# Perceiver layer on one core: projecting gate and up twice in the quantized feed-forward, and folding squares on GpSimd in the first 20 steps of cross-attention

## The diff under test

In the feed-forward each projection is made twice. The first time VectorE takes only its maximum, from PSUM, and nothing is stored; the second time ScalarE evicts it with the scale and the rounding constant in one instruction. ScalarE takes the constant off again and makes the sigmoid; VectorE does the rest; GpSimd does nothing. Most work is in 6 pieces of 1,024 columns instead of 12 of 512. The scales of gate and up aren't multiplied in but carried to where they are used. The feed-forward's weights are transposed in self-attention, ahead of its last step. In the steps 0 to 19 of cross-attention GpSimd adds the halves of each head's squares, and VectorE's sum is over 32 columns instead of 64.

```diff
+            def fold_squares(n, c):
+                by_head = squares[0:rows_of(c), :].rearrange("p (h d) -> p h d", d=HD)
+                pool.wait_ge(squared.sem, squared.ended(n + KEYS_AHEAD))
+                low, high = by_head[:, :, 0:HD // 2], by_head[:, :, HD // 2:HD]
+                pool.tensor_tensor(low, low, high, ALU.add).then_inc(halved, 1)
...
                 if on.low:
                     split_lo(n + LOW_AHEAD, at_step(p, c, LOW_AHEAD)[1])
+                if on.keys and no_values(p, c):
+                    fold_squares(n, at_step(p, c, KEYS_AHEAD)[1])
...
+                width = HD // 2 if folded else HD
+                dve.tensor_reduce(ssq[0:r, c * H:(c + 1) * H],
+                                  squares[0:r, :].rearrange("p (h d) -> p h d", d=HD)[:, :, 0:width],
                                   AX_X, ALU.add).then_inc(summed.sem, 1)
...
 # self-attention, after step TILES - 2, on TensorE and on ScalarE:
+                if i == TILES - 2:
+                    turn_ffn_weights()
...
+                if i == TILES - 2:
+                    save_ffn_weights()
...
 # feed-forward, ScalarE:
+            def evict_rounded(i, to, j):
+                act.wait_ge(projected, j + 1)
+                act.activation(to, bank[j % RB][:, :], ACT.Identity, bias=shift[:, 0:1],
+                               scale=peak[:, i, 1:2]).then_inc(evicted, 1)
+            def make_whole(tensor, cols, done):
+                act.activation(tensor[:, cols], tensor[:, cols], ACT.Identity, bias=shift[:, 1:2]).then_inc(done, 1)
...
+            act.wait_ge(scale_ready, GATE + 1)
+            for m in range(PIECES):
+                for a in range(2):
+                    evict_rounded(GATE, gate[:, chunk(*of_piece(m, a))], gate2_job(m, a))
+                act.wait_ge(evicted, 2 * m + 2)
+                make_whole(gate, piece(m), gate_whole)
+                act.wait_ge(gate_whole, m + 1)
+                act.activation(sig[:, piece(m)], gate[:, piece(m)], ACT.Sigmoid, scale=peak[:, GATE, 2:3]).then_inc(sig_ready, 1)
+            act.wait_ge(scale_ready, UP + 1)
+            for m in range(PIECES):
+                for a in range(2):
+                    evict_rounded(UP, up[:, chunk(*of_piece(m, a))], up2_job(m, a))
+                act.wait_ge(evicted, N + 2 * m + 2)
+                make_whole(up, piece(m), up_whole)
+                if m >= EARLY_UP:
+                    round_silu(m)
             for n in range(N):
+                act.wait_ge(o_rounded, n + 1)
+                make_whole(gate, nth(n), o_whole)
...
 # VectorE, after the gate scale:
+            for m in range(EARLY_UP):
+                up_maximum(m, 0)
+                up_maximum(m, 1)
+                round_sig(m)
+                up_maximum(m, 2)
+                silu(m)
+                up_maximum(m, 3)
+                silu_maximum(m)
...
+            for m in range(EARLY_UP, PIECES):
+                round_sig(m)
+                if m == EARLY_UP:
+                    peak_of_all(UP)
+                silu(m)
+                if m == EARLY_UP:
+                    scale_of(UP)
+                silu_maximum(m)
+            dve.wait_ge(silu_seen, PIECES)
+            find_scale(SILU, parts[:, SILU, 0:PIECES], per=peak[:, GATE, 2:3])
...
+            for m in range(PIECES + 2):
+                if m < EARLY_UP:
+                    round_silu(m)
+                if 1 <= m <= PIECES:
+                    product(m - 1)
+                if m >= 2:
+                    o_maximum(m - 2)
...
+            for q in range(Q):
+                dve.wait_ge(down_ps, q + 1)
+                part = slice(q * HALF, (q + 1) * HALF)
+                dve.scalar_tensor_tensor(out=res[:, part], in0=bank[q][:, :], scalar=peak[:, O, 2:3], in1=x2[:, part],
+                                         op0=ALU.mult, op1=ALU.add).then_inc(res_ready, 1)
...
 # TensorE, after the first gate projections and the gate scale:
+            for m in range(EARLY_UP):
+                gate2(m)
+                for r in range(UP_PER):
+                    n = UP_PER * m + r
+                    project(up1_job(m, r), KI + n % KI, n // KI)
+            for m in range(EARLY_UP, PIECES):
+                gate2(m)
+            global_peak(UP)
+            for m in range(PIECES):
+                for a in range(2):
+                    k, q = of_piece(m, a)
+                    project(up2_job(m, a), KI + k, q)
```

More of the change, by code:

```diff
@@ L131, in ending, with no_values @@
     return isinstance(p, int) and p == B + 1
+def no_values(p, c):
+    return isinstance(p, int) and 0 <= p * NC + c < NC + LAG
 class On:
@@ L1310, in step, with save_ffn_weights @@
                         act.activation(w["v2"][t % 2][:, half(k)], four[k][:, :], ACT.Copy).then_inc(v_saved, 1)
+            def save_ffn_weights():
+                act.wait_ge(ffn_w_turned, 1)
+                act.activation(wT[:, 0:HALF], work[0][:, :], ACT.Copy).then_inc(ffn_w_saved, 1)
+                act.wait_ge(ffn_w_turned, 2)
+                act.activation(wT[:, HALF:2 * FF], work[1][:, 0:2 * FF - HALF], ACT.Copy).then_inc(ffn_w_saved, 1)
+                act.wait_ge(ffn_w_turned, 3)
+                act.activation(wdT[:, :], sc[0][:, 0:FF], ACT.Copy).then_inc(ffn_w_saved, 1)
             act.preload_act_table_set(EXP_LN)
@@ L1499, in score, with turn_ffn_weights @@
                                 last.then_inc(scored, 1)
+            def turn_ffn_weights():
+                pe.wait_ge(ffn_w_ready, 3)
+                pe.wait_ge(v_saved, 4 * TILES)
+                pe.wait_ge(masked, 2 * TILES)
+                for bank, first, count in ((work[0], 0, 4), (work[1], 4, 2), (sc[0], 6, 3)):
+                    for g in range(count):
+                        last = pe.transpose(bank[:, g * P:(g + 1) * P], ffn_w[:, (first + g) * P:(first + g + 1) * P], ident[:, :])
+                    last.then_inc(ffn_w_turned, 1)
             def step(i):
@@ L1519, in _, with ffn @@
                 step(i)
-def ffn(nc, sem, ident, arena, x2, z, z_peak, w, out):
+                if i == TILES - 2:
+                    turn_ffn_weights()
+            pe.wait_ge(ffn_w_saved, 3)
+def ffn(nc, sem, ident, arena, x2, z, z_peak, wT, wdT, out):
     KI = FF // P
@@ L1531, in ffn @@
     N = KI * Q
-    RB = 6
+    PIECES = N // 2
+    RB = 5
+    EARLY_UP = PIECES // 2
     with ExitStack() as ctx:
@@ L1542, in ffn @@
         sig = arena[:, 2 * KI * TOK:3 * KI * TOK]
+        zT = arena[:, 3 * KI * TOK:(3 * KI + 1) * TOK]
+        res = arena[:, (3 * KI + 1) * TOK:(3 * KI + 2) * TOK]
         ones = sb("f_ones", [1, P])
@@ L1545, in ffn @@
         peak = sb("f_peak", [P, 5, 3])
+        unit = sb("f_unit", [P, 1])
         one = sb("f_one", [1, 5])
-        res = arena[:, (3 * KI + 1) * TOK:(3 * KI + 2) * TOK]
+        shift = sb("f_shift", [P, 2])
         bank = [ctx.enter_context(nc.psum_tensor(f"f_bank{i}", [P, HALF], F32)) for i in range(8)]
-        ones_ready = sem("f_ones_ready")
-        links = sem("f_links")
-        w_turned, w_saved = sem("f_w_turned"), sem("f_w_saved")
+        consts, links, scale_ready = sem("f_consts"), sem("f_links"), sem("f_scale_ready")
         peak_part, peak_turned, peak_one, peak_spread = (sem(f"f_peak_{n}") for n in ("part", "turned", "one", "spread"))
         z_quantized, z_turned, z_saved = sem("f_z_quantized"), sem("f_z_turned"), sem("f_z_saved")
[L1556 to L1565, removed]
+        projected, seen, evicted = sem("f_projected"), sem("f_seen"), sem("f_evicted")
+        gate_whole, sig_ready, sig_rounded = sem("f_gate_whole"), sem("f_sig_ready"), sem("f_sig_rounded")
+        silu_ready, silu_seen, unit_ready = sem("f_silu_ready"), sem("f_silu_seen"), sem("f_unit_ready")
+        silu_rounded = {e: sem(f"f_silu_rounded_{e}") for e in ("dve", "act")}
+        up_whole, o_ready, o_seen = sem("f_up_whole"), sem("f_o_ready"), sem("f_o_seen")
+        o_rounded, o_whole = sem("f_o_rounded"), sem("f_o_whole")
         down_ps, res_ready, stored = sem("f_down_ps"), sem("f_res_ready"), sem("f_stored")
@@ L1568, in ffn, with chunk, nth, piece @@
         Z, GATE, UP, SILU, O = range(5)
[L1570 to L1593, removed]
+        UP_PER = N // EARLY_UP
+        GATE2, GATE2_LATE = N, N + EARLY_UP * (2 + UP_PER)
+        UP2 = GATE2_LATE + 2 * (PIECES - EARLY_UP)
+        def chunk(k, q):
+            return slice(k * TOK + q * HALF, k * TOK + (q + 1) * HALF)
+        def nth(n):
+            return chunk(n % KI, n // KI)
+        def piece(m):
+            at = m % KI * TOK + m // KI * 2 * HALF
+            return slice(at, at + 2 * HALF)
+        def of_piece(m, a):
+            return m % KI, m // KI * 2 + a
+        def gate2_job(m, a):
+            return GATE2 + m * (2 + UP_PER) + a if m < EARLY_UP else GATE2_LATE + (m - EARLY_UP) * 2 + a
+        def up1_job(m, r):
+            return GATE2 + m * (2 + UP_PER) + 2 + r
+        def up2_job(m, a):
+            return UP2 + 2 * m + a
+        def wait_bank(pe, j):
```

(179 more changed lines are left out.)

34 lines of the change are left out of this document (21 added, 13 removed).

## The computation

```python
def act_qdq(x):
    qmax = 2.0 ** (ACT_BITS - 1) - 1.0
    scale = jnp.maximum(jnp.max(jnp.abs(x)) / qmax, 1e-12)
    return jnp.clip(jnp.round(x / scale), -qmax - 1.0, qmax) * scale
...
x = act_qdq(x)
up = act_qdq(x @ lpbq_dequant(w_up).T)
gate = act_qdq(x @ lpbq_dequant(w_gate).T)
sig = fixed_qdq_u16(jax.nn.sigmoid(gate))      # rounds to multiples of 1/65536
gate = act_qdq(gate * sig)
o = act_qdq(gate * up)
return o @ lpbq_dequant(w_down).T
...
# in cross-attention, for queries and for keys:
var = jnp.mean(jnp.square(x), axis=-1, keepdims=True)
return x * jax.lax.rsqrt(var + EPS) * w
```

## Where the time went without the edit

| | us |
|---|---|
| median of 3 runs (2474.33 to 2478.04) | 2475.48 |
| the profiled execution's own time | 2475.1 |
| its span | 2473.1 |
| VectorE's first instruction in the feed-forward | 2350.11 |
| gate projections' last maximum begins | 2370.36 |
| gate scale's reciprocal begins | 2372.55 |
| up scale's reciprocal begins | 2403.42 |
| gated scale's reciprocal begins | 2420.27 |
| output scale's last step begins | 2453.17 |
| down projection begins | 2456.41 |
| TensorE, VectorE, ScalarE, GpSimd busy | 2310.8, 2117.5, 1333.1, 1528.0 |

### Its profile

How to read it: one execution, slowest core, us unless ns; L and a number is a source line. 1 busy time by engine, 2 the same in 40 slices (tenths; PEclk the granted TensorE clock), 3 DMA queues, 4 the chain that set the end, 5 groups by cost and what they waited for, 6 DMA issues and landing times. The chain is left out here.

```text
span 2473.1 us, 57460 instructions
## 1 busy us (share of the span) xinstructions
PE 2310.8 (93%) x16359; PEld 1935.2 (78%) x16359; DVE 2117.5 (86%) x3384; ACT 1333.1 (54%) x2566; POOL 1528.0 (62%) x1117
## 2 busy tenths in 40 slices
PE   6988999999999999999999999999999998999842
PEld 3666888888888888888888888888888878776522
DVE  6779999998999999999999999999999995576657
ACT  4744555555555555555555555555555534355440
POOL 3424777777777777777777777777777750011155
PEclk8999999999999999999999999999999999999965
DMA  2432122222222222222222222222222226220000
GB/s 81 164 121 47 43 52 58 55 53 53 53 53 52 53 61 53 52 52 52 61 53 53 56 63 52 53 53 52 52 52 52 52 80 191 70 70 2 2 1 17
DMA packets 441099, 145.04 MB, mean 59 GB/s; under 512 B 365344, under 2 KB 423616, under 8 KB 440896
## 3 DMA queue, kind: packets, MB, share of 16 engines
q1 hardware_dynamic: 440880, 143.50, 23.4%
q10 hardware_dynamic: 144, 0.52, 0.1%
HBM read 109.17 MB, written 34.73 MB: 58 GB/s over the span
## 5 line engine op out<-in xcount | busy, mean ns | idle before, releaser
L451 POOL TENSOR_TENSOR probs<-arena,best_all 128x1024 f32 (+2 forms) x397 | 944.0, 2378 | 420.8 <-DVE best L817 398.9
L1061 PEld LDWEIGHTS u_ps<-rows,probs 128*128 128x128 f32 x6656 | 800.1, 191 | 54.7 <-issue 13.3
L1061 PE MATMUL u_ps<-rows,probs 128*128 (+1 forms) x6656 | 810.8, 275 | 9.1 <-ACT probs L648 5.0
L802 DVE SCALAR_TENSOR_TENSOR arena<-s_ps,mask,rrms 128x512 f32 (+2 forms) x832 | 604.0, 727 | 113.4 <-PE s_ps L938 111.7
L648 ACT ACTIVATE probs<-probs 128x1024 f32<-128x1024 f32 (+1 forms) x416 | 441.0, 1061 | 415.0 <-POOL probs L451 401.7
L778 DVE TENSOR_REDUCE ssq<-squares 128x16 f32<-128x1024 f32 (+1 forms) x416 | 501.2, 1205 | 34.7 <-ACT squares L606 34.7
L606 ACT ACTIVATE squares<-k_ps 128x512 f32<-128x512 f32 (+1 forms) x832 | 451.3, 591 | 50.1 <-DVE ssq L778 25.1
L817 DVE TENSOR_TENSOR best<-best,arena 128x1024 f32<-128x1024 f32 (+1 forms) x352 | 446.3, 1268 | 0.1
L936 PE MATMUL k_ps<-w_hi,cT_hi 128*128 128x512 f32 (+1 forms) x832 | 361.9, 435 | 12.4 <-ACT squares L606 12.3
L487 POOL TENSOR_TENSOR cT_lo<-cT,cT_hi 128x128 fp32r<-128x128 f32 (+1 forms) x416 | 296.9, 714 | 107.3 <-ACT cT_hi L600 107.3
L936 PE MATMUL s_ps<-q_hi,cT_hi 128*128 (+2 forms) x832 | 330.4, 397 | 2.1 <-DVE arena L802 1.8
(11 more groups left out here) (224 smaller groups left out, 2174.4 us busy)
## 6 DMA issues: line engine op xcount, KB each, us to landing
stage<-in_ctx SPq DMA_DIRECT2D x1536, 16.0 KB, 1.7
rows<-in_ctx SPq DMA_DIRECT2D x32, 768.0 KB
queries<-probs SPq DMA_DIRECT2D x16, 1024.0 KB, 4.0
q_plain<-queries SPq DMA_DIRECT2D x32, 512.0 KB, 3.3
best_all<-best_rows SPq DMA_DIRECT2D x31, 512.0 KB, 3.6
u_transposed<-uT_sb SPq DMA_DIRECT2D x124, 128.0 KB, 2.6
a_uT<-u_transposed SPq DMA_DIRECT2D x10, 1024.0 KB, 4.9
arena<-u_transposed SPq DMA_DIRECT2D x6, 1024.0 KB, 5.0
```

The lines of the kernel that those rows point to most:

```text
L451: pool.tensor_tensor(probs[0:r, slot_of(c, PRING), :], scores_at(b, c), best_all[0:r, bass.ds((b % 2) * HL, HL)], ALU.subtract).then_inc(s ...
L802: dve.scalar_tensor_tensor(out=scores_at(p, c, h * HALF, HALF).rearrange("p (h l) -> p h l", l=L), in0=s_ps[h][0:r, :].rearrange("p (h l) ...
L1061: last = pe.matmul(u_ps[g // 3][:, at:at + UW], probs[0:r, s, g * P:(g + 1) * P], rows, start=(c == 0 and g % 3 == 0), stop=(c == NC - 1), ...
```

## Forecast, written ahead of the run

It took the feed-forward's 123 us chain of global maxima, mostly GpSimd-bound, and nearly always busy VectorE in the first 20 cross-attention steps as limits: 2475.5 - 32 (feed-forward) - 6 (folding) = 2437.5 us, range 2429 to 2447.

## Measured

Run time went down by 1.4%.

| | before | changed |
|---|---|---|
| median, us | 2474.9 (4 runs) | 2440.14 (4 runs, 2438.7 to 2441.62) |
| the profiled execution's own time | 2475.1 | 2441.62 |
| its span | 2473.1 | 2439.8 |
| feed-forward's first VectorE instruction | 2350.11 | 2343.61 |

The ratio is 0.9863, 95% interval 0.985 to 0.9876: 34.8 us by the medians. Of the 33.3 us between the two spans, 26.8 lie in the feed-forward (122.99 to 96.19 us from its first VectorE instruction to the end) and 6.5 ahead of it. Part of the 6.5 us is not the change's: the tenth sum of squares, the last ahead of the folded ones, already began at 139.17 us in the trace before and at 137.16 in this one.

A forecast was written before the change was run, and what follows sets the result against it.

The forecast's parts named there:

- GpSimd bounds most of that chain: Feed-forward: GpSimd's sigmoid rounding, 6.02 us for three chunks, and its up and gated rounding bound most; all goes.
- VectorE was said to have nothing to do: Feed-forward before the change: VectorE idles while GpSimd rounds up, 2408.3 to 2428.6, then the gated tensor for 8.06 us.
- The gate scale 3 us sooner: Feed-forward start: weights already turned and gate maxima read from PSUM bring the gate scale 3 us sooner, to 2370.
- Early pieces at VectorE's pace: Feed-forward after the gate scale: three early pieces at VectorE's pace take about 19 us with start-up.
- The three late pieces: Feed-forward, after the early pieces: three late ones at ScalarE's pace take about 10 us.
- The gated scale follows near 2403: Feed-forward: after the early and late pieces, the scale of the gated tensor comes near 2403.
- ScalarE's remaining up pieces at 3.3 us each: Feed-forward after the gated scale: ScalarE's remaining up pieces, 3.3 us each, end near 2415.
- The output scale 69 us after the start: Feed-forward: the output scale comes near 2419 instead of 2453, after ScalarE's remaining up pieces.
- The down projection no sooner after its scale: Feed-forward end: the down projection begins no sooner after the output scale than before.
- TensorE at half clock as the way to slower: Feed-forward: 48 projections at 1.74 us, 84 us; feed-forward about 130 us, end near 2482; chance of slower 0.02.
- Folding, 6 us: First 20 cross-attention steps: shorter reduction saves 0.5 us a step, 10 us at most; 6 us gained.
- the row's trip through memory or the sharing of memory: Folded cross-attention steps: the maximum row's memory trip and memory sharing with VectorE keep back some of at most 10 us.

## Review

### Why the prediction was right, and which of its steps missed

The main cause of the 34.8 us is that GpSimd no longer stands in the feed-forward's chain of scales. In the kernel before, its 1.92 us of sigmoid rounding beside 0.95 us of scaling set a pace of 2.82 us a chunk up to the up scale; moving that rounding alone to VectorE, with each projection still made once, took 10.4 us off this stage and 16.8 us off the feed-forward, and the kernel went from 2474.64 to 2455.72 us (one run each). Its rounding of up then stood ahead of that of the gated tensor; with the 24 instructions on up left out, the stage from the gated scale to the output scale went from 32.70 to 18.07 us, where the changed kernel has 18.16. The changed kernel's two stages are 8.4 and 14.5 us shorter, 23.0 of the feed-forward's 26.8.

Point by point:

- That GpSimd bounds most of that chain, and that all of it goes: right, by both of these runs. One reading in it was off: during GpSimd's 8.06 us of rounding the gated tensor VectorE was said to have nothing to do. It idled only before, from 2420.4 to 2429.4; then its first product was under way and lasted 7.8 us instead of 0.68. Both delays go when GpSimd leaves, so the forecast of the stage, 32.7 to 16 us, did not suffer from it. That the misreading cost nothing is luck.
- The gate scale 3 us sooner, near 19.9 us after the start of the feed-forward: right, 19.4. Whether the weights' transposes, now in the last steps of self-attention, were free there is not shown: between the maxima of token tiles 13 and 16 lie 27.50 us in the changed kernel and 26.40 to 26.48 in four kernels with the old self-attention, but 27.69 in a fifth, the one that rounds the gated tensor on VectorE.
- Early pieces at VectorE's pace, 19 us with start-up: right, from the gate scale to the end of the last early maximum it took 19.6 us. The three late pieces, put at about 10 us, took 11.4.
- "The gated scale follows near 2403", 53 us after the start: this step failed. It came at 57.8. The forecast put at nothing the place of the scale search in TensorE's queue, which is worked in order: the transpose for the gated scale stood behind 12 up projections, the last of which waited for banks that ScalarE empties, and VectorE stood idle for 6.11 us. With the search moved ahead of the last six of them, the scale came at 52.3 us and the feed-forward took 90.6 us instead of 96.2, 1.1 of these 5.6 us by a down projection at a higher granted clock. The Trainium skill, in "PSUM — Partial Sum Buffer", section "Engine vs sequencer instructions", says that matmuls "start and complete in program order"; the trace agrees, with the transpose at 2399.93 right behind the projection that began at 2398.96.
- ScalarE's remaining up pieces at 3.3 us each: undersized, they took 3.64 us. The 1.06 us for 1,024 columns came from an instruction without a per-partition operand (one value for each partition, read from a tile); the one that takes the constant off has one and took 1.15, the one with scale and constant has two and took 1.23, and a 512-column eviction with both 0.77 instead of 0.60. The Trainium skill, in "ScalarE: Activation LUTs", section "What ACT_TABLE_LOAD costs", puts about 93 ns on each per-partition operand; the trace agrees, with 0.09 and 0.17 us.
- The output scale 69 us after the start: 76.0. 4.9 of the 7 us are the gated scale's, the rest is the stage behind it, 18.2 us for a forecast 16. The forecast let ScalarE's up pieces set its length; they ended 9.2 us before the output scale, and it was VectorE, without a gap, that set it.
- The down projection no sooner after its scale: right within half a microsecond, 2.7 us after the scale's last step where it had been 3.2, and from the output scale to the end it took 20.2 us where it had been 20.1.
- TensorE at half clock as the way to slower: it didn't come. The granted clock was 1.00 from 2363 to 2401.5, during the second projections, where it had been 0.66 from 2373 to 2404; at 0.87 us each the added projections nearly hid behind VectorE and ScalarE. TensorE worked without a gap from 2362.7 to 2383.6, and the transpose for the up scale came 0.8 us after VectorE was ready for it.
- Folding, 6 us: right in size, though the bounds are wide. The kernel before with the folding alone measured a ratio of 0.9975 (0.9964 to 0.9986), 6.2 us with 3.5 to 8.9 as bounds. In the traces the 20 steps took 6.8 us less, and 3.4 us of this, on the mean, were left at the end of cross-attention. The folded steps come before TensorE becomes the limit (in the kernel before it was busy for 63 of 80 us from 150 to 230 us, for all of 120 us from 300 to 420 us). A single step could fall from 3.78 to 3.24 us, the whole 0.53 us of the shorter sum; why others gained less, and what took part of the gain back, is not shown. That the row's trip through memory or the sharing of memory did it, as forecast, was not tested.

Sum: 32 + 6 was forecast; 26.8 + 6.2 = 33.0 us is what the pieces give, beside 34.8 by the medians (the interval of the ratio allows 30.7 to 37.1). The rest, 1.8 us, is within the spread of the stages ahead: in four kernels that are equal up to there the feed-forward began between 2346.2 and 2350.1, and most of that spread (4.9 us, from 134.3 to 139.2) was there at the tenth sum of squares. So the forecast time was only 2.6 us off for two reasons: the 6 us missed at the gated scale were small beside what GpSimd's leaving gave, and by luck the stages ahead of the feed-forward gave some 2 us more than the 6 of the folding (34.8 less 26.8 is 8.0).

Left open: what projecting twice gives by itself, as no run kept the rest and projected once; and why VectorE's product stood still beside GpSimd's rounding in the kernel before, while with the up rounding left out GpSimd was the one that slowed down. The order in which they began is not the difference: in both the product began 0.8 us after GpSimd's first rounding.

### What to carry to other kernels

In a chain of global reductions list every engine's queue in order and ask of each scale search what stands ahead of it there; a short search behind a dozen matmuls that wait for banks cost 6.1 us here, and moving one line gave 4.5 us of them back (the medians of the two kernels, not timed side by side, differ by 4.0). An engine that works "on the side" (GpSimd here) is harmless only while its queue is shorter than the stage it runs beside: leaving out one tensor's rounding gave 14.6 us, and moving twelve instructions to another engine gave 18.9 us, more than half of what the whole rewrite gave. And compare two traces from a point that the change hasn't reached yet: of 6.7 us between two of them here, 4.4 were there before the change began to act. A forecast that counts operations by engine needs the order as well as the sum.

### What the hardware showed that I had not expected

- VectorE's product of two tensors lasted 7.8 us instead of 0.68 while GpSimd ran twelve roundings back to back at 0.67 us each; with the up rounding left out the same pair met, the product lasted 1.1 us at most, and GpSimd's twelve took 13.83 us instead of 8.06. That GpSimd has long been busy is not enough to hold the product: with the sigmoid rounding moved to VectorE, GpSimd had worked without a gap since 2390.31, and still the longest product beside its twelve roundings lasted 1.17 us and these took 13.14. The Trainium skill, in "GPSIMD Engine Reference", section "8. Key points", says that GpSimd shares its memory interfaces with VectorE and contends with its instructions that have two inputs there; the traces agree that both engines pay, and show that either may pay nearly all of it.
- On GpSimd the kind of operation mattered at one and the same size: for 128x512, adding and taking a minimum with constants took 1.92 us, multiplying and adding with one per-partition operand 0.67 to 0.69 when VectorE was not in its way. On VectorE the first form took 0.41 us.
- In the changed kernel with the search for the gated scale moved forward TensorE stood idle for 1.64 us around 2393, and the granted clock was 0.50, the lower of its two levels, from 2395.2 to 2400.5: six projections took 8.26 us. It cost next to nothing: VectorE had no gap there, and ScalarE waited for TensorE once, for 0.27 us.
